# An attention layer over a graph on eight cores: scores multiplied and chunk sums merged on GpSimd, copies on ScalarE, other chunks, and more steps in halves

## The chip, the cores and the metric

The kernel runs on all 8 cores of one Trainium2 chip, with no exchange between them. Each core has TensorE (PE, matrix products into PSUM; PEld is its loading of stationary operands), VectorE (DVE), ScalarE (ACT), GpSimd (POOL), and SyncE (SP), which here only issues transfers. The metric is the device time of one execution in microseconds, that of the slowest core; a lower time is better. The time shown for a kernel is the median of its runs.

## The reference

With `x` of 8192 x 128 (fp32), `adj` of 8192 x 8192 (int32, 0 or 1), `W` of 128 x 128 and a vector `a` of two halves:

```
Wh = x @ W
e  = leaky_relu((Wh @ a2)[:, None] + (Wh @ a1)[None, :], 0.2)
attention = softmax(where(adj > 0, e, -1e9), axis=1)
h  = elu(attention @ Wh)
out = layernorm(x + h, axis=-1)
```

## The kernel before, in words

A core owns 1024 queries, as T = 8 tiles of 128. It goes over all 8192 keys as 64 blocks of 128. The scores are factored: the weight of query q and key k is, up to factors that leave the softmax unchanged, the greater of a query term r[q] and a key term u[k], and zero where adj is 0. The products are formed with x itself, scaled per key, and the projection by W comes at the end.

**A step.** For each of 64 steps SP loads a slab of adj (512 KB, `L264`) into one of 12 slots, once the mask of twelve steps earlier has freed it. ACT turns it into a mask of zeros and very large numbers (`masks`, L324), waiting for the landing. DVE forms the weights as min(max(r, u), mask) in one instruction (`weights`, L469), r lying in PSUM. ACT scales the block of x (`scaled_x`, L341) into z_all, with one more column that holds the key's factor. PE multiplies the weights of each of the eight tiles with the scaled block (`product`, L679) and adds the result up in PSUM. Where a step stands in `HALVED` (steps 0 to 23) mask and weights are made in two halves of 512 columns, and PE starts on the first four tiles after the first half.

**Full and pair steps.** Up to step FULL - 1 = 47 a step is one block and all eight tiles. The last 16 blocks are taken in pairs: steps 48 to 55 cover the first four tiles of two blocks each, steps 56 to 63 the other four tiles. Weights of a pair step are two instructions of 512 columns (`pair_weights`, L477). The products of the last four steps (`BY_TILE`) are ordered by tile, so that a tile's sum is finished ahead of the next.

**Chunks.** The blocks are grouped into chunks of 8, 8, 8, 12, 12 and 16. Key scores are relative to a running maximum, so a new chunk needs the maximum over all keys so far. For a chunk, pieces of x (four blocks, 256 KB) are loaded on SP's queue between slabs of adj (`X_PIECES`, whose last entry is the step before whose slab the piece is loaded). DVE multiplies each block with the key vector and sums along the row (`score`, L445), takes a maximum (L450); PE spreads it over the partitions (`spread`, L698); DVE forms arguments (`exponents`, L452) and ACT the exponentials (`exponentials`, L327): u, the key's factor, and f, the ratio between the old maximum and the new. Each chunk has its own PSUM sums, in two sets of banks in turn. When PE is through with chunk c, its sums are joined to the earlier ones: for chunk 0 ACT copies them to `merged` (L371), for chunks 1 to 4 DVE computes merged = merged x f + sums straight from PSUM (`merge`, L489 to L496), MERGE_LAG = 4 steps after the chunk's end. PE must not start chunk c + 2 in the same banks before.

**Mean of x.** GpSimd adds up all pieces of x in 15 additions (L301), each held until the step in `SUM_AFTER`, then folds them (L304, L305). PE forms the mean (L771); DVE, after step 53 (`BASE_AFTER`), adds a minute multiple of it to `merged` scaled by the last f (L545). This is the last use of `merged` before the units.

**The order around the end.** All engines run programs written out in order; waits are on semaphores. DVE: weights up to step 58, then sums of units 0 and 1 (`sums`, L556 to L562: tiles 0 to 3, whose products end with the first half of the pair steps), then `late_weights` of the last five steps, then the tail by units. PE: transposes of units 0 and 1 behind step 58, then the remaining products by tile, projection by W, and so on. The tail is a chain through PE, DVE and ACT for each unit: transpose, copy, project, divide, elu, residual, layer norm, store.

Of the kernel before, what the change touches and what calls it, by code (L numbers as in the profile page):

```python
# [13 lines left out]
NB = N // P  # L14
CHUNKS = [T, 8, 8, 12, 12, 16]
START = [sum(CHUNKS[:c]) for c in range(len(CHUNKS))]
# [17 lines left out]


FULL = 48
PAIRS = (NB - FULL) // 2
# [17 lines left out]

SCORE_AFTER = {piece[3]: [k] for k, piece in enumerate(X_PIECES) if piece[0] > 0}
ARGS_AFTER = {6: 1, 14: 2, 22: 3, 34: 4, 46: 5}

SUM_AFTER = {1: 5, 2: 7, 3: 8, 4: 11, 5: 13, 6: 17, 7: 19, 8: 21, 9: 27, 10: 30, 11: 32, 12: 39, 13: 42, 14: 45, 15: 47}
# [26 lines left out]
def build(nc, x, adjT, W, WTa, out):  # L86
# [4 lines left out]
    with ctx:  # L91
# [90 lines left out]

        def parts_of(c):
            flat = merged.rearrange("p t e -> p (t e)")
            six = flat[:, 0:6 * E].rearrange("p (k n) -> p k n", k=2)
            return [(six, acc_set[c][:, 0:2, 0:3 * E]), (flat[:, 6 * E:8 * E], acc_set[c][:, 2, 0:2 * E])]
# [85 lines left out]
        @block.gpsimd  # L272
        def _(pool):
            steps = [0]

            def after(ins):

                steps[0] += 1
                ins.then_inc(s_pool, 1)
                pool.wait_ge(s_pool, steps[0])  # L280

            after(nc.gpsimd.memset(ident[:, :], 0.0))
            nc.gpsimd.affine_select(out=ident[:, :], in_=ident[:, :], compare_op=ALU.not_equal, fill=1.0, base=0,
                                    pattern=[[-1, P]], channel_multiplier=1).then_inc(s_const, 1)
# [8 lines left out]
            for k in range(1, len(X_PIECES)):  # L293
# [6 lines left out]
                pool.wait_ge(s_wts, SUM_AFTER[k] + 1)  # L300
                nc.gpsimd.tensor_tensor(x_acc[:, :, :], rows_of(0) if k == 1 else x_acc[:, :, :], rows_of(k),  # L301
                                        ALU.add).then_inc(s_xa, 1)
            pool.wait_ge(s_xa, len(X_PIECES) - 1)
            after(nc.gpsimd.tensor_tensor(x_acc[:, 0:2, :], x_acc[:, 0:2, :], x_acc[:, 2:4, :], ALU.add))  # L304
            nc.gpsimd.tensor_tensor(x_sum[:, :], x_acc[:, 0, :], x_acc[:, 1, :], ALU.add).then_inc(s_xs, 1)  # L305

        @block.scalar
        def _(act):
# [47 lines left out]
            for i in range(1, NB):  # L356
                if i in HALVED:
                    masks(i, 0, HQ).then_inc(s_mask_half, 1)
                    masks(i, HQ, NQ).then_inc(s_mask, 1)
                else:  # L360
                    masks(i).then_inc(s_mask, 1)
                if i < FULL + PAIRS:
                    for j in blocks_of(i):
                        scaled_x(j)
                if i in EXP_AFTER:
                    exponentials(EXP_AFTER[i])
                if i == END[0] + MERGE_LAG - 1:

                    act.wait_ge(s_used, END[0])
                    for m, sums in parts_of(0):  # L370
# [54 lines left out]
        def _(dve):  # L425
# [12 lines left out]
            def score(k):  # L438

                c, lo, hi, _ = X_PIECES[k]  # L440
                dve.wait_ge(s_x[k], 16)
                for j in range(START[c] + lo, START[c] + hi):
                    if j >= DOT_SLOTS:
# [44 lines left out]

            def merge(c):  # L489

                dve.wait_ge(s_used, END[c])
                dve.wait_ge(s_merge, c)
                for m, sums in parts_of(c):
                    last = nc.vector.scalar_tensor_tensor(out=m, in0=m, scalar=f[:, c:c + 1], in1=sums,  # L494
                                                          op0=ALU.mult, op1=ALU.add)
                last.then_inc(s_merge, 1)  # L496

            score(0)
# [23 lines left out]
            for i in range(NB - 5):  # L522
# [12 lines left out]
                if i in ARGS_AFTER:  # L535
                    exponents(ARGS_AFTER[i])
                if i in MERGE_AFTER:
                    merge(MERGE_AFTER[i])
                if i == BASE_AFTER:
# [122 lines left out]
        def _(pe):  # L662
# [183 lines left out]
```

## Time and profile before

| what | value |
|---|---|
| median of 3 runs | 146.84 us (146.82 to 148.0) |
| the profiled execution | 147.58 us |
| its span, slowest core (core 5) | 145.8 us; all cores 144.7 to 145.8 |
| granted TensorE clock, mean of a core | 0.978 to 0.993 |
| busy, share of the span: PE, PEld | 90%, 87% |
| busy: DVE, ACT, POOL | 84%, 70%, 15% |
| read from HBM by one core | 37.88 MB |

The span is the time from a core's first to its last instruction; the execution's own time also holds what lies around it. Busy time is that of the engine's instructions, in which waits are not counted. Matrix products overlap each other, so a busy PE need not be at its peak. All rows further down are of core 5, in microseconds from its first instruction.

### The profile page before, as it was taken

How to read it: one execution, taken by the hardware profiler on the slowest of the kernel's cores; microseconds unless marked ns; L12 is line 12 of the kernel's file. 1: busy time of each engine (PE TensorE's matmuls, PEld its weight loads, DVE VectorE, ACT ScalarE, POOL GpSimd, SP SyncE). 2: the span in 40 equal slices, each digit the busy share in tenths (PEclk: the TensorE clock that was granted, in tenths of full speed). 3: DMA queues.
4: the chain of work that ended last, by engine and by line, in shares of the span. 5: the costliest groups of instructions: out<-in, count | busy, mean ns of one | idle time of the engine just before them, and what ended most of it. 6: DMA issues, size and time to landing. Idle time of an engine off the chain costs nothing.

```text
span 145.8 us, 3171 instructions; the slowest of 8 cores (144.7 to 145.8 us)
## 1 busy us (share of the span) xinstructions
PE 131.6 (90%) x1104; PEld 126.9 (87%) x1104; DVE 122.7 (84%) x325; ACT 101.5 (70%) x202; POOL 21.3 (15%) x26
## 2 busy tenths in 40 slices
PE   7888999999999899989999999989999899996630
PEld 7757999999999799979999999979999899995610
DVE  0579999889989999798989798799879999965582
ACT  3259687898857877955888776488999776223562
POOL 2000004521312330031230031214300000000000
PEclk9999999999999999999999999999999999999995
DMA  4899999999999999999999999999999990000112
GB/s 124 202 310 311 358 317 299 346 359 319 340 323 294 300 296 334 354 305 329 336 346 324 336 321 267 307 326 352 345 321 330 354 319 39 0 0 0 40 36 72
DMA packets 12543, 38.61 MB, mean 265 GB/s; under 512 B 1392, under 2 KB 2288, under 8 KB 12528
## 3 DMA queue, kind: packets, MB, share of 16 engines
q1 hardware_dynamic: 12384, 38.15, 81.3%
q10 hardware_dynamic: 144, 0.26, 0.5%
q8 instruction: 9, 0.15, 0.4%
q14 instruction: 6, 0.05, 0.2%
HBM read 37.88 MB, written 0.52 MB: 263 GB/s over the span
## 4 chain that ended last, share of the span: by engine, by line
DMA 23%; DVE 20%; issue 7%; ACT 7%; PE 3%; DVEq 0%; ACTq 0%
DMA adj<-adjT 23%; DVE wts L477 10%; ACT mask L324 3%; PE acc_b L679 2%; DVE wts L469 2%; ACT z_all L341 1%; DVE stats L597 1%; DVE z_all L545 1%; DVE x_all L573 1%; DVE z_all L559 1%; ACT ln_var L393 1%; DVE x_all L590 1%; PE acc_a L748 1%; ACT x_all L377 1%; DVE dot L445 1%
## 5 line engine op out<-in xcount | busy, mean ns | idle before, releaser
L324 ACT ACTIVATE mask<-adj 128x512 bf16<-128x512 int32 (+1 forms) x86 | 68.5, 823 | 21.5 <-DMA adj<-adjT 21.0
L679 PE MATMUL acc_b<-z_all,wts 128*128 128x129 f32 x576 | 67.5, 276 | 2.6 <-DVE wts L469 2.1
L469 DVE SCALAR_TENSOR_TENSOR wts<-r_ps,u,mask 128x512 f32<-128x512 f32 (+1 forms) x72 | 63.7, 922 | 7.3 <-ACT mask L324 6.6
L679 PEld LDWEIGHTS acc_b<-z_all,wts 128*128 128x128 f32 x576 | 65.6, 192 | 3.9 <-issue 3.6
L679 PE MATMUL acc_a<-z_all,wts 128*128 128x129 f32 x448 | 52.4, 276 | 1.0 <-DVE wts L469 0.5
L679 PEld LDWEIGHTS acc_a<-z_all,wts 128*128 128x128 f32 x448 | 50.9, 192 | 2.1 <-issue 1.6
L301 POOL TENSOR_TENSOR x_acc<-x_acc,x_all 128x512 f32<-128x512 f32 x14 | 17.9, 1278 | 61.5 <-DVE wts L469 61.5
L341 ACT ACTIVATE z_all<-x_all,z_all 128x128 f32<-128x128 f32 x64 | 24.1, 389 | 0.0
L477 DVE SCALAR_TENSOR_TENSOR wts<-r_ps,u,mask 128x512 f32<-128x512 f32 x32 | 21.7, 743 | 1.6 <-ACT mask L324 1.3
L445 DVE SCALAR_TENSOR_TENSOR dot<-x_all,k_key 128x128 f32<-128x128 f32 x64 | 14.7, 285 | 0.4 <-DMA x_all<-x 0.3
L387 ACT ACTIVATE x_all<-x_all 128x256 f32<-128x256 f32 (+1 forms) x5 | 1.9, 372 | 6.4 <-DVE x_all L573 5.9
L665 PEld LDWEIGHTS acc_b<-ones 128*128 128x128 f32 x26 | 4.8, 272 | 1.5 <-DVE ones L434 1.1
L665 PE MATMUL acc_b<-ones 128*128 128x128 f32 x26 | 5.1, 361 | 1.1 <-DVE ones L434 1.1
L445 DVE DVE_READ_ACCUMULATOR dot<-x_all,k_key 128x1 f32 x64 | 5.2, 82 | 0.0
L301 POOL TENSOR_TENSOR x_acc<-x_all 128x512 f32<-128x512 f32 x1 | 1.3, 1305 | 19.8 <-DVE wts L469 19.8
L573 DVE TENSOR_TENSOR x_all<-acc_a,rden 128x256 f32<-128x256 f32 x3 | 1.3, 422 | 3.4 <-PE acc_a L748 3.4
L330 ACT ACTIVATE u<-u_arg 128x8 f32<-128x8 f32 (+2 forms) x6 | 1.3, 212 | 3.7 <-DVE b_arg L463 3.6
L436 DVE COPY k_key<-acc_b 128x128 f32<-128x128 f32 x1 | 0.3, 290 | 3.9 <-PE acc_b L672 3.9
L393 ACT ACTIVATE ln_var<-mean_var,eps 128x2 f32<-128x2 f32 (+1 forms) x5 | 1.5, 291 | 2.7 <-DVE mean_var L604 2.7
L738 PE MATMUL acc_a<-ident,z_all 128*128 128x128 f32 x5 | 1.1, 295 | 2.0 <-DVE z_all L559 2.0
L748 PE MATMUL acc_a<-w_in,s_t 128*128 128x128 f32 x16 | 2.5, 281 | 0.4 <-ACT s_t L382 0.4
L494 DVE SCALAR_TENSOR_TENSOR z_all<-z_all,f,acc_b 128x774 f32<-128x774 f32 (+1 forms) x4 | 2.8, 743 | 0.0
(67 smaller groups left out, 56.4 us busy)
## 6 DMA issues: line engine op xcount, KB each, us to landing
adj<-adjT SPq DMA_DIRECT2D x64, 512.0 KB, 17.7
x_all<-x SPq DMA_DIRECT2D x15, 256.0 KB, 17.4
out<-x_all SPq DMA_DIRECT2D x3, 128.0 KB, 1.8
x_all<-x ACTq DMA_DIRECT2D x1, 256.0 KB, 3.7
out<-x_all SPq DMA_DIRECT2D x2, 64.0 KB, 2.0
wa_t<-WTa SPq DMA_DIRECT2D x1, 65.0 KB, 2.7
w_in<-W SPq DMA_DIRECT2D x1, 64.0 KB, 16.5
```

The source lines that it names most:

```text
L301: nc.gpsimd.tensor_tensor(x_acc[:, :, :], rows_of(0) if k == 1 else x_acc[:, :, :], rows_of(k), ALU.add).then_inc(s_xa, 1)
L324: return nc.scalar.activation(mask[:, i % MASK_SLOTS, lo:hi], adj[:, i % ADJ_SLOTS, lo:hi], ACT.Relu, scale=OPEN)
L341: nc.scalar.activation(z_all[:, i, 0:D], x_all[:, i, :], ACT.Copy, scale=z_all[:, i, D:E])\
L393: nc.scalar.activation(ln_var[:, lo:hi], mean_var[:, lo:hi, 1], ACT.Ln, bias=eps[:, :]).then_inc(s_ln, 1)
L445: nc.vector.scalar_tensor_tensor(out=dot[:, j % DOT_SLOTS, :], in0=x_all[:, j, :], scalar=1.0, in1=k_key[:, :], op0=ALU.mult, op1=ALU.mult ...
L469: return nc.vector.scalar_tensor_tensor(out=wts[:, i % W_SLOTS, lo:hi], in0=r[:, lo:hi], scalar=u[:, i:i + 1], in1=mask[:, i % MASK_SLOTS, ...
L477: last = nc.vector.scalar_tensor_tensor(out=wts[:, i % W_SLOTS, k * HQ:k * HQ + HQ], in0=r[:, q], scalar=u[:, j:j + 1], in1=mask[:, i % MA ...
L494: last = nc.vector.scalar_tensor_tensor(out=m, in0=m, scalar=f[:, c:c + 1], in1=sums, op0=ALU.mult, op1=ALU.add)
L573: last = nc.vector.tensor_tensor(h_scaled[:, lo:hi, :], h, rden[:, lo:hi].unsqueeze(2).to_broadcast([P, hi - lo, D]), ALU.mult)
L665: nc.tensor.matmul(warm_ps, ones[:, :], ones[:, :], start=True, stop=True)
L679: return nc.tensor.matmul(acc(c, t), lhs, z_all[:, j, :], start=j == START[c] and place(c, t)[2] == 0, stop=j == END[c] - 1, skip_group_ch ...
L748: last = nc.tensor.matmul(h_ps[n % 2][:, t - lo, :], s_t[:, t, :], w_in[:, :], start=True, stop=True)
```

## The change

Chunk sizes become 8, 8, 12, 12, 12, 12; the loads of x stand elsewhere in the queue; pair steps begin at step 52 instead of 48; all 52 steps before are in halves. From the fifth piece of x on, GpSimd multiplies a piece with the key vector in one instruction of 512 columns, and DVE only sums it along the rows, one step after the place in the table. The sums of every chunk but the last are copied from PSUM by ACT, behind its part of step END[c] + 2 (MERGE_LAG = 3), chunk 0 into `merged` and the others into a new buffer `chunk_sums`; PE's waits are for that copy. GpSimd scales `merged` by f (`scale_old`) and adds the copied sums (`merge`), 1032 columns each. Its program is one written list, held at the ends of DVE's exponents. The x_mean product moves from step 50 to 54, base from 53 to 57.

```diff
-CHUNKS = [T, 8, 8, 12, 12, 16]
+CHUNKS = [T, 8, 12, 12, 12, 12]
...
-X_PIECES += [(2, 4 * k, 4 * k + 4, (10, 12)[k]) for k in range(2)]
-X_PIECES += [(3, 4 * k, 4 * k + 4, (16, 18, 20)[k]) for k in range(3)]
-X_PIECES += [(4, 4 * k, 4 * k + 4, (26, 29, 31)[k]) for k in range(3)]
-X_PIECES += [(5, 4 * k, 4 * k + 4, (38, 41, 43, 44)[k]) for k in range(4)]
+X_PIECES += [(2, 4 * k, 4 * k + 4, (9, 11, 12)[k]) for k in range(3)]
+X_PIECES += [(3, 4 * k, 4 * k + 4, (20, 22, 24)[k]) for k in range(3)]
+X_PIECES += [(4, 4 * k, 4 * k + 4, (32, 34, 36)[k]) for k in range(3)]
+X_PIECES += [(5, 4 * k, 4 * k + 4, (43, 46, 48)[k]) for k in range(3)]
...
-MERGE_LAG = 4
+MERGE_LAG = 3
...
-HALVED = list(range(24))
-FULL = 48
+HALVED = list(range(52))
+FULL = 52
...
-ARGS_AFTER = {6: 1, 14: 2, 22: 3, 34: 4, 46: 5}
-X_MEAN_AFTER = 50
-BASE_AFTER = 53
-MERGE_AFTER = {END[c] + MERGE_LAG - 1: c for c in range(1, NC - 1)}
-SPREAD_AFTER = {4: 1, 12: 2, 20: 3, 31: 4, 44: 5}
+PRODUCTS = 4
+SCORE_AFTER = {piece[3] + (k >= PRODUCTS): [k] for k, piece in enumerate(X_PIECES) if piece[0] > 0}
+ARGS_AFTER = {6: 1, 14: 2, 26: 3, 38: 4, 50: 5}
+X_MEAN_AFTER = 54
+BASE_AFTER = 57
+COPY_AFTER = {END[c] + MERGE_LAG - 1: c for c in range(NC - 1)}
+SPREAD_AFTER = {4: 1, 13: 2, 25: 3, 37: 4, 49: 5}
...
+            def multiply(k):
+                pool.wait_ge(s_x[k], 16)
+                c, lo, _, _ = X_PIECES[k]
+                pool.wait_ge(s_sk, START[c] + lo)
+                nc.gpsimd.tensor_tensor(dot[:, :, :], rows_of(k), k_key[:, :].unsqueeze(1).to_broadcast([P, 4, D]),
+                                        ALU.mult).then_inc(s_prod, 1)
+            def scale_old(c):
+                pool.wait_ge(s_bu, c + 1)
+                if c == 1:
+                    pool.wait_ge(s_copied, 1)
+                else:
+                    pool.wait_ge(s_merge, c - 1)
+                nc.gpsimd.tensor_tensor(merged, merged, f[:, c:c + 1].unsqueeze(2).to_broadcast([P, T, E]), ALU.mult)\
+                    .then_inc(s_old, 1)
+            def merge(c):
+                pool.wait_ge(s_old, c)
+                pool.wait_ge(s_copied, c + 1)
+                nc.gpsimd.tensor_tensor(merged, merged, chunk_sums[:, :, :], ALU.add).then_inc(s_merge, 1)
...
+            pool.wait_ge(s_arg, 6)
+            add(13)
+            add(14)
+            add(15)
             pool.wait_ge(s_xa, len(X_PIECES) - 1)
             after(nc.gpsimd.tensor_tensor(x_acc[:, 0:2, :], x_acc[:, 0:2, :], x_acc[:, 2:4, :], ALU.add))
             nc.gpsimd.tensor_tensor(x_sum[:, :], x_acc[:, 0, :], x_acc[:, 1, :], ALU.add).then_inc(s_xs, 1)
+            scale_old(4)
+            merge(4)
...
+                if i in COPY_AFTER:
+                    c = COPY_AFTER[i]
+                    act.wait_ge(s_used, END[c])
+                    if c >= 2:
+                        act.wait_ge(s_merge, c - 1)
+                    for m, sums in parts_of(c, merged if c == 0 else chunk_sums[:, :, :]):
                         last = nc.scalar.activation(m, sums, ACT.Copy)
+                    last.then_inc(s_copied, 1)
...
+                if k >= PRODUCTS:
+                    dve.wait_ge(s_prod, k - PRODUCTS + 1)
+                    nc.vector.reduce_sum(sk[:, START[c] + lo:START[c] + hi], dot[:, :, :], AX.X).then_inc(s_sk, 4)
...
-            def merge(c):
-                dve.wait_ge(s_used, END[c])
-                dve.wait_ge(s_merge, c)
-                for m, sums in parts_of(c):
-                    last = nc.vector.scalar_tensor_tensor(out=m, in0=m, scalar=f[:, c:c + 1], in1=sums,
-                                                          op0=ALU.mult, op1=ALU.add)
-                last.then_inc(s_merge, 1)
...
-                    dve.wait_ge(s_merge, NC - 1)
+                    dve.wait_ge(s_merge, NC - 2)
```

## Rows read from the trace of the kernel before

**Rows 1.** Page, busy time by engine, and GB/s in 40 slices of the span.
```profile
PE 131.6 (90%) x1104; PEld 126.9 (87%) x1104; DVE 122.7 (84%) x325; ACT 101.5 (70%) x202; POOL 21.3 (15%) x26
...
GB/s 124 202 310 311 358 317 299 346 359 319 340 323 294 300 296 334 354 305 329 336 346 324 336 321 267 307 326 352 345 321 330 354 319 39 0 0 0 40 36 72
```

**Rows 2.** Waits (in all, times, longest); page's groups (busy, mean | idle before).
```profile
ACT mask L324 <- DMA adj<-adjT: 21.0, 34, 1.7
...
L679 PE MATMUL acc_b<-z_all,wts 128*128 128x129 f32 x576 | 67.5, 276 | 2.6 <-DVE wts L469 2.1
L679 PE MATMUL acc_a<-z_all,wts 128*128 128x129 f32 x448 | 52.4, 276 | 1.0 <-DVE wts L469 0.5
```

**Rows 3.** Page, the chain that ended last, shares of the span by engine.
```profile
DMA 23%; DVE 20%; issue 7%; ACT 7%; PE 3%; DVEq 0%; ACTq 0%
```

**Rows 4.** Timeline of ACT, 96 to 124 us: start, duration, instruction, [idle before].
```profile
96.53 1.06 ACT L324 ACTIVATE mask<-adj 128x1024 bf16<-128x1024 int32 x1 [0.44 <-DMA adj<-adjT]
...
99.62 0.22 ACT L330 ACTIVATE u<-u_arg 128x16 f32<-128x16 f32 x1 [0.46 <-DVE b_arg L463]
...
105.49 1.04 ACT L324 ACTIVATE mask<-adj 128x1024 bf16<-128x1024 int32 x1
...
108.56 1.04 ACT L324 ACTIVATE mask<-adj 128x1024 bf16<-128x1024 int32 x1
...
123.13 1.06 ACT L324 ACTIVATE mask<-adj 128x1024 bf16<-128x1024 int32 x1 [0.23 <-DMA adj<-adjT]
```

**Rows 5.** Timeline of DVE, 106 to 128 us.
```profile
106.57 1.41 DVE L477 SCALAR_TENSOR_TENSOR wts<-r_ps,u,mask 128x512 f32<-128x512 f32 x2 [1.07 <-ACT mask L324]
107.89 1.40 DVE L494 SCALAR_TENSOR_TENSOR z_all<-z_all,f,acc_b 128x774 f32<-128x774 f32 x2
...
111.85 0.28 DVE L542 TENSOR_SCALAR x_mean<-acc_a 128x128 f32<-128x128 f32 x1
...
113.50 6.68 DVE L477 SCALAR_TENSOR_TENSOR wts<-r_ps,u,mask 128x512 f32<-128x512 f32 x10
120.09 0.41 DVE L559 TENSOR_TENSOR z_all<-z_all,acc_a 128x258 f32<-128x258 f32 x1
...
121.14 6.67 DVE L477 SCALAR_TENSOR_TENSOR wts<-r_ps,u,mask 128x512 f32<-128x512 f32 x10
```

**Rows 6.** Timeline of PE, 118 to 129 us.
```profile
118.70 5.52 PE L679 MATMUL acc_b<-z_all,wts 128*128 128x129 f32 x48
...
127.95 0.68 PE L679 MATMUL acc_b<-z_all,wts 128*128 128x129 f32 x4 [0.17 <-DVE wts L477]
```

**Rows 7.** Groups of POOL by shape, whole span: busy, mean ns | idle before.
```profile
L301 POOL TENSOR_TENSOR x_acc<-x_acc,x_all 128x512 f32<-128x512 f32 x14 | 17.9, 1278 | 61.5 <-DVE wts L469 61.5
...
L304 POOL TENSOR_TENSOR x_acc<-x_acc 128x256 f32<-128x256 f32 x1 | 0.7, 729 | 0.1
...
L305 POOL TENSOR_TENSOR x_sum<-x_acc 128x128 f32<-128x128 f32 x1 | 0.5, 458 | 0.1
```

**Rows 8.** Groups of DVE by shape, whole span.
```profile
L469 DVE SCALAR_TENSOR_TENSOR wts<-r_ps,u,mask 128x1024 f32<-128x1024 f32 x24 | 30.4, 1279 | 5.1 <-ACT mask L324 4.5 <-issue 0.5
...
L445 DVE SCALAR_TENSOR_TENSOR dot<-x_all,k_key 128x128 f32<-128x128 f32 x64 | 14.7, 285 | 0.4 <-DMA x_all<-x 0.3
...
L450 DVE TENSOR_REDUCE sk_max<-sk 128x1 f32<-128x64 f32 x1 | 0.2, 220 | 0.0
...
L450 DVE TENSOR_REDUCE sk_max<-sk 128x1 f32<-128x8 f32 x1 | 0.2, 161 | 0.0
```

**Rows 9.** Timeline of ACT, 30 to 34 us: a copy of sums, then a halved step.
```profile
30.80 1.07 ACT L371 ACTIVATE z_all<-acc_b 128x774 f32<-128x774 f32 x2
31.76 1.15 ACT L324 ACTIVATE mask<-adj 128x512 bf16<-128x512 int32 x2
32.80 0.39 ACT L341 ACTIVATE z_all<-x_all,z_all 128x128 f32<-128x128 f32 x1
33.10 1.15 ACT L324 ACTIVATE mask<-adj 128x512 bf16<-128x512 int32 x2
```

More of the change, by code:

```diff
@@ L53 @@
 TINY = 2.0 ** -100
-SCORE_AFTER = {piece[3]: [k] for k, piece in enumerate(X_PIECES) if piece[0] > 0}
-ARGS_AFTER = {6: 1, 14: 2, 22: 3, 34: 4, 46: 5}
-SUM_AFTER = {1: 5, 2: 7, 3: 8, 4: 11, 5: 13, 6: 17, 7: 19, 8: 21, 9: 27, 10: 30, 11: 32, 12: 39, 13: 42, 14: 45, 15: 47}
-X_MEAN_AFTER = 50
-BASE_AFTER = 53
-MERGE_AFTER = {END[c] + MERGE_LAG - 1: c for c in range(1, NC - 1)}
-SPREAD_AFTER = {4: 1, 12: 2, 20: 3, 31: 4, 44: 5}
+PRODUCTS = 4
[5 more added lines that the diff above has]
+SPREAD_AFTER = {4: 1, 13: 2, 25: 3, 37: 4, 49: 5}
 EXP_AFTER = {START[c] - 1: c for c in range(1, NC)}
@@ L114, in build @@
         dot = sb("dot", [P, DOT_SLOTS, D])
+        chunk_sums = sb("chunk_sums", [P, T, E])
         sk = sb("sk", [P, NB])
@@ L181, in chunk_of, with parts_of @@
             return next(c for c in range(NC) if i < END[c])
-        def parts_of(c):
-            flat = merged.rearrange("p t e -> p (t e)")
+        def parts_of(c, at):
+            flat = at.rearrange("p t e -> p (t e)")
             six = flat[:, 0:6 * E].rearrange("p (k n) -> p k n", k=2)
@@ L216, in build @@
         s_used = sem("weight_blocks_used")
+        s_copied = sem("sums_of_chunks_copied")
+        s_old = sem("old_sums_scaled")
         s_merge = sem("chunks_merged")
+        s_prod = sem("pieces_of_x_multiplied_by_k_key")
         s_xs = sem("x_sum_ready")
@@ L291, in rows_of, with add @@
                 return x_all[:, START[c] + lo:START[c] + hi, :]
-            for k in range(1, len(X_PIECES)):
+            def add(k):
                 if k == 1:
@@ L298, in _ @@
                     pool.wait_ge(s_xa, k - 1)
-                pool.wait_ge(s_wts, SUM_AFTER[k] + 1)
                 nc.gpsimd.tensor_tensor(x_acc[:, :, :], rows_of(0) if k == 1 else x_acc[:, :, :], rows_of(k),
                                         ALU.add).then_inc(s_xa, 1)
+            def multiply(k):
[16 more added lines that the diff above has]
+                nc.gpsimd.tensor_tensor(merged, merged, chunk_sums[:, :, :], ALU.add).then_inc(s_merge, 1)
+            pool.wait_ge(s_arg, 2)
+            add(1)
+            add(2)
+            multiply(4)
+            add(3)
+            multiply(5)
+            multiply(6)
+            pool.wait_ge(s_arg, 3)
+            scale_old(1)
+            add(4)
+            add(5)
+            merge(1)
+            multiply(7)
+            add(6)
+            multiply(8)
+            multiply(9)
+            pool.wait_ge(s_arg, 4)
+            add(7)
+            add(8)
+            scale_old(2)
+            merge(2)
+            multiply(10)
+            add(9)
+            multiply(11)
+            multiply(12)
+            pool.wait_ge(s_arg, 5)
+            add(10)
+            add(11)
+            scale_old(3)
+            merge(3)
+            multiply(13)
+            add(12)
+            multiply(14)
+            multiply(15)
+            pool.wait_ge(s_arg, 6)
+            add(13)
+            add(14)
+            add(15)
             pool.wait_ge(s_xa, len(X_PIECES) - 1)
@@ L366, in _ @@
                     exponentials(EXP_AFTER[i])
-                if i == END[0] + MERGE_LAG - 1:
-                    act.wait_ge(s_used, END[0])
-                    for m, sums in parts_of(0):
+                if i in COPY_AFTER:
[4 more added lines that the diff above has]
+                    for m, sums in parts_of(c, merged if c == 0 else chunk_sums[:, :, :]):
                         last = nc.scalar.activation(m, sums, ACT.Copy)
-                    last.then_inc(s_merge, 1)
+                    last.then_inc(s_copied, 1)
                 if i == X_LESS1_AFTER:
@@ L440, in score @@
                 c, lo, hi, _ = X_PIECES[k]
-                dve.wait_ge(s_x[k], 16)
-                for j in range(START[c] + lo, START[c] + hi):
+                if k >= PRODUCTS:
+                    dve.wait_ge(s_prod, k - PRODUCTS + 1)
+                    nc.vector.reduce_sum(sk[:, START[c] + lo:START[c] + hi], dot[:, :, :], AX.X).then_inc(s_sk, 4)
+                else:
+                    dve.wait_ge(s_x[k], 16)
+                for j in range(START[c] + lo, START[c] + hi) if k < PRODUCTS else ():
                     if j >= DOT_SLOTS:
@@ L536, in _ @@
                     exponents(ARGS_AFTER[i])
-                if i in MERGE_AFTER:
-                    merge(MERGE_AFTER[i])
                 if i == BASE_AFTER:
@@ L696, in spread @@
                 if c >= 2:
-                    pe.wait_ge(s_merge, c - 1)
+                    pe.wait_ge(s_copied, c - 1)
                 nc.tensor.matmul(spread_ps[c], sk_max[:, c:c + 1].to_broadcast([P, P]), ident[:, :],
@@ L723, in _ @@
                     if c >= 2:
-                        pe.wait_ge(s_merge, c - 1)
+                        pe.wait_ge(s_copied, c - 1)
                 for t in range(T):
@@ L756, in _ @@
                 if i == FULL:
-                    pe.wait_ge(s_merge, NC - 2)
+                    pe.wait_ge(s_copied, NC - 2)
                 if i == FULL + PAIRS:
-                    pe.wait_ge(s_merge, NC - 1)
+                    pe.wait_ge(s_copied, NC - 1)
                 wait_for_weights(i, tiles_of(i)[0])
```

1 line of the change is left out of this document (removed).

## The prediction

> **What bounds the kernel now.** I read the page first: the transfers run at about 330 GB/s from the fourth slice to the 33rd, about 120 us, while PE is busy 90%, DVE 84% and ACT 70% of the span, and POOL 15% [rows 1]. So three things lie within a tenth of each other, and no share alone names the bound. The waits tell more [rows 2]: ACT waits 21.0 us for adj, so it follows the transfers for most of the run; TensorE's products lose only 2.6 and 1.0 us in all to idle time. What is saved on DVE in the middle is therefore worth at most what PE lost there, 3.6 us. The chain of waits [rows 3] gives 23% to the transfers and 20% to DVE, and in order of time the transfers come first, DVE last. The end is read from the timelines. ACT stops waiting for transfers after the mask at 96.53 us and is then its own bound: from the exponentials at 99.62 to the mask of step 51 at 105.49 it takes 5.87 us, and pair steps follow each other by (108.56 - 105.49)/2 = 1.54 us [rows 4]. DVE waits for that mask of step 51 (1.07 us) and then never again before 127.81: weights, merge, base (x_mean and the earlier sums), weights, sums, weights [rows 5]. PE has caught up with it: at 127.95 it waits 0.17 us for the last weights [rows 6]. From there the tail of units takes 18 us to 145.8, and the change does not touch it.
>
> **What the change costs and saves, part by part.**
>
> GpSimd's work is priced by its own rows [rows 7]: 1278, 729 and 458 ns for 512, 256 and 128 columns, so 2.145 ns a column, and 1278 + 520 x 2.145 = 2.39 us for 1032 columns. Twelve multiplies (1.28 us) and four pairs of scaling and adding (4.78 us) are 34.5 us, beside the 20 it has; from step 6's weights (some 23 us) to the base (118) that is 55 us of work in 95, so only its deadlines count. A multiply with a broadcast operand is not in the trace: between 0.46 us (the add of 128 columns, as if the repeats were free) and 2.56 (two passes); I take 1.28, the same instruction with as many columns. The scaling by a broadcast f lies likewise between 1.28 (half its columns) and 4.8; I take 2.39.
>
> DVE's scores of a piece were four products of 14.7/64 = 0.23 us, 0.92 in all; now it is one reduction of 512 columns. The reductions of 8 and 64 columns took 161 and 220 ns [rows 8], 1.05 ns a column, so 0.69 us; at the most four passes, some 1.2. That saves 0.23 us x 12 = 2.8 us. The four merges that go save 1.40 x 4 = 5.6 [rows 5]. Halves cost: ten half weights take 6.67 us, 1.32 for a step [rows 5], against 1.28 of one whole instruction less some 0.09 of overlap with the next, so 0.13 x 24 = 3.1 us more for steps 24 to 47 [rows 5, 8]. DVE nets about -5 us, nearly all of it where DVE waits for masks that wait for transfers: worth nothing by itself. In exchange PE may begin a step after half a mask and half the weights. That can take away part of the 3.6 us PE lost, but PE is held to the landings and cannot keep it.
>
> ACT pays. A halved step takes (33.10 - 31.76) = 1.34 us with its scaled block, and a copy of a chunk's sums 31.76 - 30.80 = 0.96 [rows 9]. Up to step 48 a step with its share of exponentials and copies (0.32 and 0.96 in twelve steps, 0.1 each) is under the 1.76 us in which a block with its eighth of x lands (589824 B at 335 GB/s, the mean of slices 26 to 32); ACT's waits of 21.0 us cover it. Moved x pieces change no byte count: by block 49 all are in, before and after; in both it lands about 3 x 524288 B / 335 GB/s = 4.7 us after block 46, whose mask began at 96.53, so at 101.3 [rows 1, 4]. SP issues each of these loads at a slot that a mask freed twelve steps earlier, so an ACT late by 2 us delays nothing there.
>
> **The last stretch, summed.** ACT starts step 49 at 101.3. Steps 49 to 51 are halved: 3 x 1.34 = 4.02. The exponentials of the last chunk and x_less1 cost 5.87 - 3 x 1.54 = 1.25 [rows 4]. Pair steps 52 to 54: 4.62. The new copy of chunk 4, which stands behind step 54 in ACT's queue: 0.96. Mask 55: 1.06. That is 113.2; nothing in it waits. DVE's weights of 55 start there; 56 and 57 follow at ACT's 1.54, so step 57's end at 113.2 + 2 x 1.54 + 1.41 = 117.7. Then base 113.50 - 111.85 = 1.65, step 58 1.32, the two sums with reciprocals 121.14 - 120.09 = 1.05, and five steps 6.67 [rows 5]: 128.4. Before it was 127.81: **0.6 us later**. The merge that left DVE (1.33 there) is paid by ACT's copy (0.96), two more halved steps' overhead, and by base and the sums standing two to four steps later, with fewer steps to run ahead.
>
> Two covers are thin. Mask 52 ends at 101.3 + 4.02 + 1.25 + 1.06 = 107.6 and its weights 1.41 later, at 109.0. From there PE needs 6 steps of (5.52 - 0.16)/3 = 1.79 and the x_mean product of 0.2 [rows 6], so it ends step 57 at 120.0, and DVE asks for those sums at 117.7 + 1.65 + 1.32 = 120.7: 0.7 us of slack. GpSimd holds the last base: it waits for the exponents of the last chunk, which DVE finishes after step 50. Step 49's second mask half ends at 102.4 and its weights at 103.2; reduction and maximum take 0.8, step 50 1.32, the exponents (four of DVE's smallest instructions, 0.16 to 0.22 each [rows 8]) 0.7: 106.0. From there three adds, two folds, scaling and merge with an estimated 0.1 at each handover: 3 x 1.28 + 0.73 + 0.46 + 4.78 + 0.8 = 10.6, so 116.6, against base at 117.7: 1.1 of slack. If that cover goes, every microsecond behind it moves the end.
>
> The Trainium skill (GPSIMD Engine Reference, Engine selection) says that two-input elementwise work belongs on VectorE, as GpSimd is about twice as slow. The trace agrees in direction: one add of 1.28 us here against 0.92 for the DVE products of as many columns. By that rule, taken as time on the path, the last chunk's 4.78 us in place of DVE's 1.40 would end the run 3.4 later; by the rows the 4.78 lie beside ACT's stretch, and the move loses only what comes after 117.7.
>
> **Rivals.**
> - Slower: GpSimd's last merge comes late. With 55 us of work where it had 20, and with a broadcast operand whose price no row shows, its final chain of 10.6 us needs to be only 10% longer before DVE's base waits. At 25% longer it ends at 119.3, base starts 1.6 later, and the end is 0.6 + 1.6 = 2.2 us behind: 149.0. For it: the thin slack. Against: the 14 adds of before keep to 1278 ns beside DVE's weights [rows 7], and an unaffected add and fold are half the chain. 0.17.
> - Faster: PE's waits are the real loss, halves remove them, and ACT's stretch is shorter than I sum (it ran with short transfers ahead of it before). Then DVE ends 1.4 earlier by the lost merge, and up to 2.2 earlier, which is the floor that the last landing sets: 123.13 + 1.06 + 1.41 = 125.6 [rows 4, 5]. The end is 144.6 to 145.4. For it: halved steps early in the run show PE starting on half a step. Against: PE waited only 0.17 at the end, so it must have gained earlier and kept it. 0.08.
> - Nothing moves: the copy is hidden behind a landing that comes late, so ACT's delay vanishes, and PE's own run sets the end: -0.3 to +0.2, 146.5 to 147.0. 0.20.
> - The forecast, +0.3 to +1.0: 0.55, 147.1 to 147.8.
>
> **How the numbers follow.** The profiled execution took 147.58 us, its span 145.8; with 0.6 it is 148.2. The median of the runs shown is 146.84, 0.74 below it; the same 0.6 on that gives 147.4. A measurement of this kernel tells about 1% (1.5 us) from no change, so forecast and third rival are "same" but for the upper bounds: scaling at 4.8 us puts GpSimd 2.4 later, 1.3 past its slack, +1.9 in all, and reductions of 1.2 put step 50 0.5 later; 0.03 of their 0.75 goes to slower, which has 0.20 with the first rival. The fast rival gives 0.07 to faster and 0.01 to same, which has 0.73. The range leaves out most of the fast rival and the upper part of the slow one: 145.9 to 148.9.
>
> **What would show it.** Right: after, ACT has no gap between about 101 and 117, DVE's longest late wait is for mask 55 (some 1 us near 113), base begins near 118 with GpSimd already done, and the last weights end at 128 to 129. Reductions of 512 columns near 0.69 us, GpSimd's 1032 columns near 2.4. Wrong: base waits for GpSimd; the sums of the first units wait for PE; ACT waits for transfers past 105; or the reductions and multiplies are late, so that DVE waits for GpSimd in mid-run.

## The result, and the profile after

The changed kernel takes 147.5 us in the median of 20 runs, against 146.73 for the kernel before in the same comparison: a ratio of 1.0048, with a 95% interval of 1.0032 to 1.0064. That is 0.7 us slower; forecast were 0.6 us and 147.4. Run once more on another occasion it stood at 1.0068 (1.0051 to 1.0085). Of all timed runs in this document two, one each of b_xless30 and a_merge_dve below, were slow with some cores at a lower granted clock, and the ratios leave them out.

The page after, busy time by engine, the granted clock in 40 slices, and the chain by engine, all of core 3, a slowest core with 145.8 us:

```profile
PE 132.8 (91%) x1104; PEld 128.4 (88%) x1104; DVE 118.5 (81%) x257; ACT 106.3 (73%) x238; POOL 53.2 (36%) x46
...
PEclk9999999999999999999999999999999999959998
...
PE 56%; DVE 16%; DMA 12%; ACT 9%; issue 5%; ACTq 0%; DVEq 0%
```

Beside [rows 1]: DVE has 4.2 us less to do, ACT 4.8 more, POOL 32 more, and the run is not faster for it. The 56% of PE in the chain lie almost wholly ahead of 83 us and in the tail: read in order of time on this core, the chain passes from the transfer of step 50 to ACT at 101.6 us, from ACT to DVE at 115.2 (but for 1.4 us on DVE near 109) and from DVE to PE at 127.4, so in the stretch that the prediction summed it names ACT and then DVE. The clock row shows a 5 near 128 us, where before all slices up to the tail's end were full; more on that below.

The groups of the new instructions (busy, mean ns | idle before):

```profile
L314 POOL TENSOR_TENSOR dot<-x_all,k_key 128x512 f32<-128x512 f32 x12 | 15.3, 1275 | 16.4 <-DVE sk L517 16.4
L331 POOL TENSOR_TENSOR z_all<-z_all,chunk_sums 128x1032 f32<-128x1032 f32 x4 | 9.5, 2381 | 3.3 <-ACT chunk_sums L445 3.3
L517 DVE TENSOR_REDUCE sk<-dot 128x4 f32<-128x512 f32 x12 | 8.1, 677 | 0.3 <-POOL dot L314 0.2
L324 POOL TENSOR_TENSOR z_all<-z_all,f 128x1032 f32<-128x1032 f32 x4 | 7.6, 1907 | 3.1 <-DVE b_arg L541 3.1
```

Three of four prices are as worked out from [rows 7, 8] (1.28, 2.39, 0.69). The scaling by the repeated f is 1.91 us, not 2.39. DVE is idle only 0.3 us in all ahead of its reductions, 0.2 of it put down to GpSimd's products.

ACT's timeline, steps 50 to 55, which answers to [rows 4]:

```profile
101.58 1.15 ACT L396 ACTIVATE mask<-adj 128x512 bf16<-128x512 int32 x2 [0.60 <-DMA adj<-adjT]
...
102.94 1.04 ACT L451 ACTIVATE x_all<-x_all 128x1024 f32<-128x1024 f32 x1
103.88 1.13 ACT L396 ACTIVATE mask<-adj 128x512 bf16<-128x512 int32 x2
...
105.22 0.20 ACT L402 ACTIVATE u<-u_arg 128x12 f32<-128x12 f32 x1
...
105.51 1.04 ACT L396 ACTIVATE mask<-adj 128x1024 bf16<-128x1024 int32 x1
...
110.12 1.05 ACT L445 ACTIVATE chunk_sums<-acc_b 128x774 f32<-128x774 f32 x2
111.08 1.04 ACT L396 ACTIVATE mask<-adj 128x1024 bf16<-128x1024 int32 x1
```

The instruction at 102.94 is x_less1, x minus 1 for the tail. After the wait of 0.60 us for the transfer of step 50, which the prediction's sum did not have, no gap is left. The copy of chunk 4 stands at 110.12 and the mask of step 55 begins 0.96 later. DVE's timeline, which answers to [rows 5]:

```profile
106.59 4.48 DVE L555 SCALAR_TENSOR_TENSOR wts<-r_ps,u,mask 128x512 f32<-128x512 f32 x6 [0.65 <-ACT mask L396]
112.15 4.48 DVE L555 SCALAR_TENSOR_TENSOR wts<-r_ps,u,mask 128x512 f32<-128x512 f32 x6 [1.09 <-ACT mask L396]
116.55 0.28 DVE L609 TENSOR_SCALAR x_mean<-acc_a 128x128 f32<-128x128 f32 x1
116.86 1.29 DVE L612 SCALAR_TENSOR_TENSOR z_all<-z_all,f,x_mean 128x1032 f32<-128x1032 f32 x1
...
120.57 6.67 DVE L555 SCALAR_TENSOR_TENSOR wts<-r_ps,u,mask 128x512 f32<-128x512 f32 x10
```

The wait of 1.09 us for mask 55 is the one that was forecast ("some 1 us near 113"); from there to 127.24 it is base, weights, sums, weights. GpSimd's last chain:

```profile
104.68 4.12 POOL L305 TENSOR_TENSOR x_acc<-x_acc,x_all 128x512 f32<-128x512 f32 x3 [5.14 <-DVE b_arg L541]
...
110.10 1.91 POOL L324 TENSOR_TENSOR z_all<-z_all,f 128x1032 f32<-128x1032 f32 x1
112.09 2.39 POOL L331 TENSOR_TENSOR z_all<-z_all,chunk_sums 128x1032 f32<-128x1032 f32 x1
```

It ends at 114.48, 2.07 ahead of base, where 1.1 were expected; base does not wait.

### The profile page after: what moved, and what is told of

Same layout as the page of the kernel before. It is cut to its first block, busy times and chain, and to the rows that moved or that the text cites. A ratio compares the mean times of both kernels' runs of the same rounds, so it can differ in the third digit from the quotient of the medians.

```text
span 145.8 us, 3206 instructions; the slowest of 8 cores (145.0 to 145.8 us)
## 1 busy us (share of the span) xinstructions
PE 132.5 (91%) x1104; PEld 128.1 (88%) x1104; DVE 118.5 (81%) x257; ACT 106.5 (73%) x238; POOL 53.1 (36%) x46
## 4 chain that ended last, share of the span: by engine, by line
PE 39%; DMA 26%; DVE 15%; ACT 11%; issue 7%; SPq 0%; ACTq 0%; DVEq 0%
PE acc_b L746 24%; DMA adj<-adjT 23%; PE acc_a L746 10%; DVE wts L555 5%; ACT mask L396 5%; ACT z_all L413 3%; DMA wa_t<-WTa 3%; PE acc_a L815 2%; PE r_ps L771 1%; DVE dot L523 1%; DVE stats L664 1%; DVE wts L547 1%; DVE z_all L612 1%; DVE z_all L626 1%; ACT ln_var L467 1%
## 5 line engine op out<-in xcount | busy, mean ns | idle before, releaser
L547 DVE SCALAR_TENSOR_TENSOR wts<-r_ps,u,mask 128x512 f32<-128x512 f32 x104 | 71.9, 744 | 9.8 <-ACT mask L396 9.4
L746 PE MATMUL acc_b<-z_all,wts 128*128 128x129 f32 x608 | 72.3, 278 | 2.7 <-DVE wts L555 1.8
L746 PEld LDWEIGHTS acc_b<-z_all,wts 128*128 128x128 f32 x608 | 70.2, 194 | 4.1 <-issue 3.7
L746 PE MATMUL acc_a<-z_all,wts 128*128 128x129 f32 x416 | 48.1, 276 | 0.5 <-DVE wts L555 0.3
L746 PEld LDWEIGHTS acc_a<-z_all,wts 128*128 128x128 f32 x416 | 47.1, 192 | 1.1 <-issue 0.4
L314 POOL TENSOR_TENSOR dot<-x_all,k_key 128x512 f32<-128x512 f32 x12 | 15.3, 1272 | 16.3 <-DVE sk L517 16.3
L555 DVE SCALAR_TENSOR_TENSOR wts<-r_ps,u,mask 128x512 f32<-128x512 f32 x24 | 16.5, 744 | 1.8 <-ACT mask L396 1.3
L331 POOL TENSOR_TENSOR z_all<-z_all,chunk_sums 128x1032 f32<-128x1032 f32 x4 | 9.5, 2385 | 3.4 <-ACT chunk_sums L445 3.4
L324 POOL TENSOR_TENSOR z_all<-z_all,f 128x1032 f32<-128x1032 f32 x4 | 7.6, 1905 | 3.1 <-DVE b_arg L541 3.1
L517 DVE TENSOR_REDUCE sk<-dot 128x4 f32<-128x512 f32 x12 | 8.1, 677 | 0.7 <-POOL dot L314 0.7
L523 DVE SCALAR_TENSOR_TENSOR dot<-x_all,k_key 128x128 f32<-128x128 f32 x16 | 3.6, 283 | 0.0
```

The source lines that it names most:

```text
L314: nc.gpsimd.tensor_tensor(dot[:, :, :], rows_of(k), k_key[:, :].unsqueeze(1).to_broadcast([P, 4, D]), ALU.mult).then_inc(s_prod, 1)
L324: nc.gpsimd.tensor_tensor(merged, merged, f[:, c:c + 1].unsqueeze(2).to_broadcast([P, T, E]), ALU.mult)\
L331: nc.gpsimd.tensor_tensor(merged, merged, chunk_sums[:, :, :], ALU.add).then_inc(s_merge, 1)
L517: nc.vector.reduce_sum(sk[:, START[c] + lo:START[c] + hi], dot[:, :, :], AX.X).then_inc(s_sk, 4)
L547: return nc.vector.scalar_tensor_tensor(out=wts[:, i % W_SLOTS, lo:hi], in0=r[:, lo:hi], scalar=u[:, i:i + 1], in1=mask[:, i % MASK_SLOTS, ...
L555: last = nc.vector.scalar_tensor_tensor(out=wts[:, i % W_SLOTS, k * HQ:k * HQ + HQ], in0=r[:, q], scalar=u[:, j:j + 1], in1=mask[:, i % MA ...
```

## The experiments

To compare runs whose transfers land at slightly different times, the table counts from the landing of block 49, the first point of the forecast's sum, read from each core's records of transfers. All figures but the ratio are means of the eight cores of one profile. "Fourth mask" is the mask of the fourth pair step (step 51 before, 55 in the changed kernel). Labels with b_ are the kernel before, those with a_ the changed kernel, each with an edit or, as "again", without one; each ratio is to runs of the kernel before from the same comparison.

| kernel | ratio to before | block 49 lands | fourth mask ends, from there | last weights end, from there | tail after them |
|---|---|---|---|---|---|
| before | 1 | 100.50 | 5.57 | 26.85 | 17.93 |
| b_again | - | 99.59 | 5.46 | 26.74 | 17.88 |
| b_xless30 | 0.9944 | 99.72 | 4.64 | 25.92 | 17.87 |
| b_xless30_half48 | 0.9971 | 100.07 | 4.68 | 25.96 | 17.91 |
| after | 1.0048 | 99.88 | 12.17 | 27.29 | 18.24 |
| a_again | 1.0068 | 99.72 | 12.40 | 27.52 | 17.95 |
| a_xless30 | 1.0061 | 99.71 | 11.99 | 27.11 | 18.28 |
| a_fill | 1.0069 | 99.96 | 12.14 | 27.26 | 17.88 |
| a_xless30_fill | 1.0041 | 99.94 | 12.08 | 27.20 | 17.80 |
| a_merge_dve | 1.0029 | 99.98 | 11.20 | 26.98 | 17.82 |
| a_score_dve | 1.0063 | 99.76 | 12.44 | 27.55 | 18.00 |
| a_regroup | 1.0111 | 99.62 | 12.64 | 28.44 | 17.88 |
| a_half24 | 1.0153 | 99.61 | 13.43 | 28.55 | 18.30 |
| a_pool_late | 1.0207 | 99.77 | 12.18 | 29.56 | 17.97 |

**The two kernels again.** Theory 1 was the prediction's: ACT's late mask, and DVE's queue behind it, set the end. Theory 2 came from the clock row above. A rival to both was chance.

> The changed kernel once more, as the anchor of this chip and as a second profile. Theory 1 (the last stretch: ACT's mask of step 55 comes late, DVE's queue behind it ends later): ratio to before 1.003 to 1.007, the mask of step 55 ends 12 us after the landing of block 49 in every core, and DVE waits about 1 us for it. Theory 2 (the clock: three waits of PE between its last steps, 0.16, 0.63 and 0.63 us, let the granted clock fall to half, which costs 0.65 us in the projection and the products behind it): again some cores, not all, show 0.5 for some 3 us near 127 us, and these are the slowest by about 0.6 us. Rival (the profile's slow cores were chance): no core shows it, and the ratio is nearer to 1.003.

> The kernel before once more, for a second profile: by the timed runs its first one was 0.8 us above the median. If that came from landings (block 49 at 100.5 us in the mean of the cores, against 99.7 to 99.9 in the others), this one shows block 49 near 99.8 and the last weights near 126.6 in the mean, 26.8 after that landing as in the first; no core shows the half clock before 138 us.

Both profiles of before put the last weights 26.74 and 26.85 us behind the landing of block 49, both of the changed kernel 27.29 and 27.52: 0.4 to 0.8 us later, 0.6 in the mean, the size of the forecast. The first profile of before had simply landed late, by 0.9 us. The half clock showed in three cores of the first profile after and in one of the second, each time among the slowest.

**x_less1 out of ACT's late stretch.** One edit, on either kernel, moves this ACT instruction to a step where ACT waits for transfers:

```diff
-X_LESS1_AFTER = 50
+X_LESS1_AFTER = 30
```

> The kernel before with x_less1 moved from step 50 to step 30 in the same way. Theory 1: there the mask of step 51 ends DVE's last wait (1.07 us), and 0.94 of it goes: the last weights end 0.9 us earlier, unless PE is the bound at once (it waited 0.17 us for the last weights); ratio 0.994 to 0.997. Rival (PE's own run sets the end of before): no more than 0.2 us, ratio 0.998 to 1.0.

> The changed kernel with ACT's x_less1 (1.04 us) moved from step 50 to step 30, where ACT waits for transfers. Theory 1 as it stood in the prediction (ACT's own sum sets the mask of step 55): the mask comes 0.94 earlier after the landing of block 49, and the run is 0.6% faster than the changed kernel, ratio to before 0.998 to 1.000. Theory 1b (behind x_less1 the exponents of the last chunk are due next: landing of block 49, its weights, reduction, step 50's weights, exponents, then ACT): only 0.1 to 0.7, mean 0.3 us, earlier, ratio 1.001 to 1.003, and ACT now waits 0.2 to 0.8 us for DVE's arguments ahead of step 52. Theory 2 alone (clock): no change, since PE still waits for the last weights; ratio as that of the changed kernel.

On the kernel before the ratio is 0.9944 (0.9926 to 0.9961), 0.8 us faster, and the fourth mask and the last weights come 0.8 to 0.9 us earlier: 0.94 us of ACT's work is worth 0.8 to 0.9 us of the run. This is the fastest version seen, ahead of both kernels. DVE's late waits for masks on its slowest core (1.07 us in [rows 5]; the other seven cores have only the first of these two):

```profile
99.62 2.94 DVE L477 SCALAR_TENSOR_TENSOR wts<-r_ps,u,mask 128x512 f32<-128x512 f32 x4 [0.24 <-ACT mask L324]
102.96 2.94 DVE L477 SCALAR_TENSOR_TENSOR wts<-r_ps,u,mask 128x512 f32<-128x512 f32 x4 [0.40 <-ACT mask L324]
```

On the changed kernel the same edit brings the last weights only 0.2 to 0.4 us forward and nothing that the runs can tell, 1.0061 (1.0042 to 1.0079). That refutes theory 1 as it stood in the prediction (0.998 to 1.000), and it misses the ratio that theory 1b gave (1.001 to 1.003) too. ACT's timeline there:

```profile
105.03 0.21 ACT L402 ACTIVATE u<-u_arg 128x12 f32<-128x12 f32 x1 [0.83 <-DVE b_arg L541]
...
110.92 1.05 ACT L396 ACTIVATE mask<-adj 128x1024 bf16<-128x1024 int32 x1
```

The freed 0.94 us have become a wait of 0.83 us for the arguments of the last chunk's exponentials (0.4 to 0.8 on seven cores, none on the eighth): the trace fits theory 1b, though its ratio was missed. In the changed kernel two chains end almost together ahead of step 52, ACT's own work and the exponents, and the prediction had summed only the first into its path. It had the figures for both: it put the exponents' end at 106.0, for GpSimd's sake, and its sum needs them on ACT at 101.3 + 4.02 + 0.94 = 106.3. With x_less1 gone that is 105.3, ahead of 106.0, and by these figures only 0.3 us is to be gained.

**The regrouping alone.** Scores and merges back on DVE, halves to step 23; only chunks, pair steps and the places of the steps are new. Core of the edit on the changed kernel (the pieces' multiplies, `scale_old`, `merge` and the copies of chunks 1 to 4 go):

```diff
-HALVED = list(range(52))
+HALVED = list(range(24))
...
-PRODUCTS = 4
+PRODUCTS = 16
...
+            def dve_merge(c):
+                dve.wait_ge(s_used, END[c])
+                dve.wait_ge(s_merge, c)
+                for m, sums in parts_of(c, merged):
+                    last = nc.vector.scalar_tensor_tensor(out=m, in0=m, scalar=f[:, c:c + 1], in1=sums,
+                                                          op0=ALU.mult, op1=ALU.add)
+                last.then_inc(s_merge, 1)
```

> One part of the change alone: chunks of 8, 8, 12, 12, 12, 12, pair steps from 52, the places of x, exponents, x_mean and base as in the changed kernel; but scores and merges on DVE as before, and halves only to step 23. Theory 1 (where ACT's mask of the fourth pair step stands to the last landing decides, and the regrouping put it there): by the rows' paces the last weights end 0.9 us later than before, ratio 1.005 to 1.008, as slow as the whole change or slower. Rival (GpSimd and the copies on ACT cost the time): no slower than before, ratio 0.998 to 1.001.

The ratio is 1.0111 (1.0081 to 1.014): the regrouping by itself costs more than the whole change, and more than theory 1 had said (1.6 us, not 0.9). DVE's and ACT's timelines show what was missing:

```profile
106.33 0.29 DVE L510 TENSOR_REDUCE kmax<-acc_a 128x1 f32<-128x128 f32 x1 [0.92 <-PE acc_a L752]
```

```profile
107.13 0.21 ACT L382 ACTIVATE u<-u_arg 128x12 f32<-128x12 f32 x1 [1.19 <-DVE b_arg L518]
107.25 0.19 ACT L384 ACTIVATE f<-f_arg 128x1 f32<-128x1 f32 x1
```

The exponents of the last chunk are formed after step 50, and PE spreads the maximum after step 49; before, steps 46 and 44. With whole steps PE starts that spread 3.1 us after DVE's weights of step 49 (mean of the cores), over one and a half of PE's steps of 1.8 us, so DVE stands 0.92 us waiting for PE, and ACT 1.19 us for DVE.

**Halves, merges and scores, one by one.** In each, one part of the change is undone.

> The changed kernel with masks and weights in halves only to step 23, as before. Theory 1b (the exponents of the last chunk are due with ACT's work ahead of mask 52; whole steps from 24 on make each landing's weights about 0.6 us later, step 49's and 50's among them): 0.3 to 1.0 us later than the changed kernel, ratio 1.008 to 1.012. Theory 1 as predicted (only ACT's sum counts): halves cost ACT 0.1 a step, so whole steps are 0.1 to 0.3 earlier, ratio 1.003 to 1.005.

> The changed kernel with the merges of chunks 1 to 4 on DVE from PSUM, as before, and no copy of them on ACT. Theory 1: the copy of chunk 4 (0.96 us) leaves ACT's last stretch, the merge (1.33) enters DVE's there in part of the wait for mask 55 (1.09): 0.3 us earlier than the changed kernel, ratio 1.002 to 1.005. Rival A (the move to GpSimd is what costs): ratio at or below 1.000. Rival B (DVE's load counts, as the change supposes): slower than the changed kernel by about 1 us, ratio 1.011 to 1.014.

> The changed kernel with all scores on DVE (four products a piece) at the same places, no multiplies on GpSimd. Theory 1: 12 pieces cost DVE 0.25 us more each, all but the last of it where DVE waits for masks: 0.0 to 0.2 us later than the changed kernel, ratio 1.005 to 1.008. Rival (GpSimd's multiplies beside DVE slow something): faster than the changed kernel, ratio below 1.003. Rival (DVE's load is the bound): 3 us later, ratio 1.026.

Halves only to step 23 (`HALVED = list(range(24))`): 1.0153 (1.012 to 1.0187), 1.2 to 1.5 us slower than the changed kernel's two readings (the last weights 1.0 to 1.3 later), the largest single part and more than theory 1b had said (1.008 to 1.012). The same two waits, in the timelines of DVE and of ACT on its slowest core:

```profile
105.64 0.29 DVE L533 TENSOR_REDUCE kmax<-acc_a 128x1 f32<-128x128 f32 x1 [1.64 <-PE acc_a L765]
```

```profile
106.44 0.21 ACT L402 ACTIVATE u<-u_arg 128x12 f32<-128x12 f32 x1 [2.08 <-DVE b_arg L541]
```

In the mean of the cores they are 1.28 and 1.55 us, in a_regroup 1.21 and 1.50. In the changed kernel with its halves ACT's exponentials at 105.22 have no such wait (above), and neither has DVE:

```profile
103.84 0.29 DVE L533 TENSOR_REDUCE kmax<-acc_a 128x1 f32<-128x128 f32 x1
```

PE begins the spread there 3.80 us after the landing of block 49 (a_again 3.94), in a_half24 5.30. So halves pay for most of what the regrouping costs, by letting PE finish step 49 sooner, and not by DVE's own time, which they lengthen. Merges back on DVE (the `dve_merge` above, no copies of chunks 1 to 4 on ACT): 1.0029 (1.0006 to 1.0052), 0.3 to 0.6 us faster than the changed kernel's two readings, with intervals that overlap; the last weights come 0.3 to 0.5 earlier. This kernel differs from a_regroup by the halves and by the scores, which are worth nothing (below), and it is 1.2 us faster: a second measure of the halves. DVE's timeline there:

```profile
107.18 4.47 DVE L544 SCALAR_TENSOR_TENSOR wts<-r_ps,u,mask 128x512 f32<-128x512 f32 x6 [0.36 <-ACT mask L388]
111.57 1.41 DVE L560 SCALAR_TENSOR_TENSOR z_all<-z_all,f,acc_b 128x774 f32<-128x774 f32 x2
```

The last merge takes the place of the wait for mask 55, whose 0.96 us of copy are gone. Moving the merges to ACT and GpSimd thus takes 5.6 us off DVE and saves nothing; by the traces it costs a little. Scores back on DVE (`PRODUCTS = 16`, no multiplies): 1.0063 (1.0037 to 1.0089), the same as the changed kernel. Twelve pieces taken off DVE are worth nothing that the runs can tell.

**GpSimd's deadline.** Three more additions ahead of the last scaling:

```diff
+            pool.wait_ge(s_xs, 1)
+            for _ in range(3):
+                after(nc.gpsimd.tensor_tensor(x_acc[:, :, :], x_acc[:, :, :], rows_of(15), ALU.add))
             scale_old(4)
```

> The changed kernel with three more additions of 512 columns on GpSimd (3.9 to 4.2 us with their handovers) ahead of the last scaling. Theory 1: base then waits for GpSimd; the profile had GpSimd done 2.0 us ahead of base, so base and the last weights come 2.0 to 2.2 us later, ratio 1.019 to 1.023, more by up to 0.6 us where the clock falls. Rival (base is not on the path, PE or ACT is): less than 1 us later, ratio under 1.013.

1.0207 (1.0179 to 1.0236), 3.0 us on before and 2.0 to 2.3 on the changed kernel. GpSimd's and DVE's timelines of its slowest core:

```profile
116.61 2.37 POOL L331 TENSOR_TENSOR z_all<-z_all,chunk_sums 128x1032 f32<-128x1032 f32 x1
```

```profile
119.08 1.29 DVE L615 SCALAR_TENSOR_TENSOR z_all<-z_all,f,x_mean 128x1032 f32<-128x1032 f32 x1 [2.39 <-POOL z_all L331]
```

Four microseconds of work, less the 2 us of cover, arrive at the end in full. The mechanism of the prediction's slow rival exists; in the changed kernel as it is, the cover was enough.

**The clock.** On core 3 (after) the last weights' waits on PE, and then the projection, in PE's timeline; below it the line of the projection on core 4, and the stretch 127.5 to 131 us of core 3 and then of core 4 (busy by engine, granted clock):

```profile
124.75 0.68 PE L746 MATMUL acc_b<-z_all,wts 128*128 128x129 f32 x4 [0.16 <-DVE wts L555]
126.07 0.68 PE L746 MATMUL acc_b<-z_all,wts 128*128 128x129 f32 x4 [0.63 <-DVE wts L555]
127.39 1.05 PE L746 MATMUL acc_b<-z_all,wts 128*128 128x129 f32 x4 [0.63 <-DVE wts L555]
128.23 1.92 PE L815 MATMUL acc_a<-w_in,s_t 128*128 128x128 f32 x8
```

```profile
127.87 1.06 PE L815 MATMUL acc_a<-w_in,s_t 128*128 128x128 f32 x8
```

```profile
127.50:131.00 3.50, 3.50 (x18) 3.50 (x19) 1.60 (x5) 0.78 (x2) 0.00 (x0) 0.51 0.00 0
```

```profile
127.50:131.00 3.50, 3.50 (x33) 3.50 (x33) 2.41 (x8) 0.83 (x2) 0.00 (x0) 1.00 0.00 0
```

On core 3 the granted clock is half (1.2 instead of 2.4 GHz) for 3.4 us from 127.6 us on, and eight products of the projection take 1.92 us instead of 1.06. The tail of the three cores with the half clock there is 18.6 us, of the five others 18.0. Filling the two longer waits:

```diff
+            def fill(n):
+                pe.wait_ge(s_st, 2)
+                for _ in range(n):
+                    nc.tensor.matmul(acc_a[:, 2, 2 * P:3 * P], ident[:, :], ident[:, :], start=True, stop=True)
...
+                    if t == LAST_TILES[0] and i >= NB - 2:
+                        fill(2)
```

> The changed kernel with two idle products (128 x 128, into unused columns of PSUM) on PE ahead of each of its waits for the weights of steps 62 and 63, 0.44 us each inside waits of 0.63 us. Theory 2: no core shows the half clock near 127 us, spans of the slowest cores fall by 0.6 us, ratio to before 0.999 to 1.003. Theory 1 alone (the order of ACT and DVE is all of it): no change, ratio that of the changed kernel, 1.004 to 1.006. Against both: the fills delay the last products and it is slower by 0.2 us.

> x_less1 moved to step 30 and the idle products ahead of the last two weights' waits, both on the changed kernel. Theory 2 (where x_less1 alone was moved, 5 of 8 cores showed the half clock near 127 us, and that took back its 0.4 us): no core shows it, the slowest span is near 144.9, ratio 1.001 to 1.004. Rival (in the timed runs the clock's fall does not decide, as the fills alone brought nothing): ratio 1.004 to 1.007, as with either alone.

PE's timeline with the fills:

```profile
125.90 0.61 PE L846 MATMUL acc_a<-ident 128*128 128x128 f32 x4
...
127.15 0.61 PE L846 MATMUL acc_a<-ident 128*128 128x128 f32 x4
127.92 0.71 PE L746 MATMUL acc_b<-z_all,wts 128*128 128x129 f32 x4 [0.16 <-DVE wts L555]
128.47 1.06 PE L815 MATMUL acc_a<-w_in,s_t 128*128 128x128 f32 x8
```

The waits shrink and none of the 16 cores of the two filled kernels shows the half clock near the projection, where 12 of 40 do in the five profiles of after, a_again, a_xless30, a_half24 and a_score_dve. But the timed runs do not follow: a_fill at 1.0069 (1.0051 to 1.0087) is as slow as a_again and outside what theory 2 asked for (0.999 to 1.003), and a_xless30_fill at 1.0041 (1.0018 to 1.0065) lies at the border between theory 2's range and the rival's and overlaps a_xless30. Nor are the waits enough: 16 cores of a_merge_dve and a_regroup and seven of a_pool_late have the same 0.16, 0.63 and 0.63 us, and none of them fell there. The eighth core of a_pool_late, its slowest, shows the half clock earlier, for 6.8 us from 121.3 on, beginning in a wait of PE for weights of 2.77 us, and has a tail of 18.7 us. So theory 2 explains 0.6 us of the slowest cores of some profiles; whether it adds to the median is open.

**Halves on the faster version.** b_xless30 with `HALVED = list(range(48))`:

> The kernel before with x_less1 at step 30 and halves up to step 47. Theory 1b (halves are worth what they take from a chunk's exponents that come late; before, those come two steps after the spread of the maximum and nothing waits long): no change beside b_xless30, ratio 0.993 to 0.996. Rival (halves by themselves let PE run ahead): 0.5 us or more faster still, ratio below 0.992. Rival (halves cost ACT and DVE): 0.3 us slower, ratio 0.996 to 0.998.

0.9971 (0.9947 to 0.9995), last weights at 25.96 against 25.92. In neither kernel does DVE wait for PE ahead of the last exponents, and ACT waits for them alike (0.63 us in the mean of b_xless30's cores, 0.71 here): where PE's lag is not in the way, halves bring nothing. The ratio lies just outside the range of theory 1b and in that of the rival by which halves cost 0.3 us; the two intervals overlap and the last weights agree, so whether they cost a little is open.

## Why the prediction was right, point by point

- **ACT's sum to mask 55** held in size: 113.2 - 101.3 = 11.9 us from the landing of block 49, measured 12.2 and 12.4. A good half of the excess is a wait that the sum did not have: on 9 of the 16 cores ACT waits 0.2 to 0.8 us more, for the transfer of step 50. That ACT's order in this stretch sets the end is shown, not merely argued, by an edit of 0.94 us that moves the kernel before by 0.8 to 0.9 us, and by the copy of chunk 4 (0.96 us), without which mask 55 comes 1.0 to 1.2 us earlier. That nothing but ACT's own work stands in the sum is wrong: the same 0.94 us taken out of the changed kernel brought 0.2 to 0.4, because the exponents are due next. [rows 4] had the sign of it, a wait of 0.46 us for DVE's arguments ahead of the exponentials, which the sum put at nothing.
- **DVE's sum behind it** held: 128.4 - 113.2 = 15.2 us, measured 15.1 in both profiles, with the wait of 1.09 us where it was put. In absolute terms the last weights came at 127.2 in the mean of the cores, not 128.4, because block 49 landed 1.4 us earlier than in the profile the sum was made on. The difference between the kernels, 0.6, is free of that.
- **GpSimd's chain** was mis-sized on the safe side: 9.8 us instead of 10.6, mostly because the scaling took 1.91 us and not 2.39, and it began 0.2 us earlier against base, so the cover was 2.1 us, not 1.1. The scores' reduction (0.68), the multiply (1.28) and the addition (2.38) were as worked out.
- **DVE's relief worth nothing** held: 4.2 us less busy (5 were expected), and a_score_dve and a_merge_dve show that neither part of it shortens the run. The rule of the Trainium skill that was weighed (GPSIMD Engine Reference, Engine selection) bears on the price, and the trace agrees in direction only: 1.28 us against 0.92 is 1.4 times. On the time GpSimd's speed bore only in a_pool_late, where its result was made late.
- **Halves** were the step that failed. The prediction gave them 0.13 us a step on DVE and no gain, as PE "is held to the landings and cannot keep it". In truth they are worth 1.0 to 1.5 us, because with exponents one step behind the spread, whole steps make DVE wait for PE and ACT for DVE. The prediction had not asked whether DVE waits there. With halves ACT hardly does, so the sum came out right without that term; to that extent the forecast was lucky.
- **The account of the 0.6 us** was right in its first item, the merge paid by ACT's copy: a_merge_dve gives back 0.3 to 0.6 us. The rest is not the small overheads that it names (halved steps, base and the sums standing later) but a loss of 1.6 us by the regrouping, most of which the halves give back.
- **The tail**, which the change was said not to touch, grew in some cores: three of eight lost 0.6 us to the half clock in the first profile after. The prediction had PE waiting for the last weights as before, 0.17 us; it waits 1.42 in three pieces, since the weights of steps 61 to 63 now are ready later than PE.

## What to carry to other kernels

Take work off an engine only after finding where its queue is released: DVE lost 4 us here and the run gained nothing, while one ACT instruction of 1 us, moved from a stretch in which ACT is the bound to one in which it waits, was worth 0.8 to 0.9 us on the kernel before. When a stretch is bound by one engine, look for the second chain that ends just ahead of the same point, because it limits what an edit there buys (0.8 to 0.9 us in one kernel, 0.2 to 0.4 in the other for the same line). When a step is moved next to the step it waits for, price the wait with the lag between the two engines at that point.

## What the runs showed of the hardware that was not expected

On GpSimd a product with one operand repeated along the row took less than an addition of two full operands of the same size: 1907 against 2381 ns for 1032 columns. With an operand repeated over whole rows (512 columns) a product took as long as an addition, 1275 against 1278 ns. And the granted clock of PE can fall to half after waits of 0.16 and twice 0.63 us among products, on some cores and not on others with the same waits and the same instructions: 12 of 40 cores in five kernels, none of 23 in three others, none of 16 with the waits filled.
